# Two attention layers on eight cores: turned blocks in a ring of seven places, and other places for the last unit's heads

### What does this kernel compute?

```python
def layer(h, adj_bias, Wq, Wk, Wv, bv, Wo, bo):        # adj_bias: adj + adj in layer 0, adj in layer 1
    q = (h @ Wq.T).reshape(b, 256, 12, 32)
    k = (h @ Wk.T).reshape(b, 256, 12, 32)
    v = (h @ Wv.T + bv).reshape(b, 256, 12, 32)
    a = jnp.einsum('bqhd,bkhd->bhqk', q, k) * 384 ** -0.5 + adj_bias[:, None]
    a = jnp.where(jnp.all(a == 0, axis=-1, keepdims=True), -jnp.inf, a)
    p = jnp.nan_to_num(jax.nn.softmax(a, axis=-1))
    return jnp.einsum('bhqk,bkhd->bqhd', p, v).reshape(b, 256, 384) @ Wo.T + bo

for l in (0, 1):
    h = jnp.maximum(layernorm(x), 0.0)
    x = x + layer(h, ...)
```

### What does the change do?

`blocks` has seven places of a pair where it had five. Places 0 to 4 serve units with an even number; units with an odd number have their first two pairs in places 5 and 6 and the other three in 2 to 4. So a unit's first two turns wait for the transfers of the unit before the last, and the third turn waits for those of the last. The transfers read places 0 to 4 or 2 to 6, and `weigh_values` finds the pairs in the changed order in `moved`. In the last unit the copied heads go to places 5 and 6, to `late_staging`, to three of the bias tiles and, for head 9 alone, to place 0, so that only head 9 waits for the last transfers; steps 8 to 11 are turned into the four score banks. To make room, layer 1's value weights take the place of layer 0's key weights.

```diff
--- before.py
+++ after.py
@@ -93,9 +93,10 @@
             return ctx.enter_context(nc.semaphore(name))
 
 
-        own_weights = [(0, n) for n in "qkvo"] + [(1, n) for n in "qkv"]
+        own_weights = [(0, n) for n in "qkvo"] + [(1, n) for n in "qk"]
         w_high = {(l, n): sb(f"w_high_{l}{n}", [P, CH, H], F32R) for l, n in own_weights}
         w_low = {(l, n): sb(f"w_low_{l}{n}", [P, CH, H], F32R) for l, n in own_weights}
+        w_high[1, "v"], w_low[1, "v"] = w_high[0, "k"], w_low[0, "k"]
         w_high[1, "o"], w_low[1, "o"] = w_high[0, "q"], w_low[0, "q"]
         v_bias = [sb(f"v_bias{l}", [P, H]) for l in range(2)]
         o_bias = [sb(f"o_bias{l}", [P, H]) for l in range(2)]
@@ -126,7 +127,10 @@
         probT = sb("probT", [P, TURNED, TILES, N])
 
 
-        blocks = sb("blocks", [P, QUADS, MOVED * TILES * TILES * HEAD])
+
+        PLACE = PAIR * TILES * TILES * HEAD
+        FREE_PLACES = 2
+        blocks = sb("blocks", [P, QUADS, (MOVED // PAIR + FREE_PLACES) * PLACE])
         moved = sb("moved", [P, QUADS, MOVED * TILES * TILES * HEAD])
         normed = sb("normed", [P, TILES, H])
 
@@ -237,11 +241,31 @@
 
             return 0 if u.k == LAST else MOVED
 
+        def place_of(u, pair):
+
+            return pair if u.k % 2 == 0 or pair >= FREE_PLACES else pair + MOVED // PAIR
+
+        def first_place(u):
+
+            return FREE_PLACES if u.k % 2 else 0
+
         def probT_of(head):
+
 
             if head >= MOVED:
                 return probT[:, head - MOVED, :, :].rearrange("p a b -> p (a b)")
-            return blocks[:, :, :].rearrange("p a b -> p (a b)")[:, head * TILES * N:(head + 1) * TILES * N]
+            if head < QUADS:
+                return blocks[:, head, MOVED // PAIR * PLACE:(MOVED // PAIR + FREE_PLACES) * PLACE]
+            if head < QUADS + 2:
+                return late_staging[:, (head - QUADS) * TILES * N:(head - QUADS + 1) * TILES * N]
+            if head < QUADS + 5:
+                return bias[head - QUADS - 2][:, :, :].rearrange("p a b -> p (a b)")
+            return blocks[:, 0, 0:TILES * N]
+
+        def bank_of_last(step):
+
+
+            return score_bank[step % GROUP] if step >= 2 * GROUP else misc_bank[BANK_OF["last"][step % 2]]
 
         def wait_moved(engine, u):
 
@@ -340,6 +364,10 @@
 
                 if moved_heads(u) == 0:
                     return
+                if u.k == 0:
+
+                    sync.wait_ge(pool_low_done, 2)
+                places = slice(first_place(u) * PLACE, (first_place(u) + MOVED // PAIR) * PLACE)
 
                 sync.wait_ge(blocks_done, u.count(MOVED // PAIR, MOVED // PAIR))
 
@@ -349,7 +377,7 @@
                         of = 2 * half + n % 2
                         to = 2 * (half ^ crossing) + n // 2
                         sync.dma_start(moved[to * HEAD:(to + 1) * HEAD, of, :],
-                                       blocks[of * HEAD:(of + 1) * HEAD, to, :]
+                                       blocks[of * HEAD:(of + 1) * HEAD, to, places]
                                        ).then_inc(blocks_moved[u.k % 2], 16)
 
             def store(u, i):
@@ -554,7 +582,7 @@
                     name = "qkvo"[u.t]
 
                     act.wait_ge(late_loaded, 16 * (u.t + 1))
-                    if name == "o":
+                    if name in "vo":
 
                         act.wait_ge(qk_ready, CH * B)
                     nc.scalar.activation(w_high[1, name][:, :, :].rearrange("p c o -> p (c o)"), late_staging[:, :],
@@ -616,13 +644,13 @@
                     return
 
                 act.wait_ge(last_turned, step + 1)
-                if step < MOVED:
+                if step == MOVED - 1:
 
                     wait_moved(act, u.before(1))
-                else:
+                if step >= MOVED:
 
                     act.wait_ge(heads_ready, u.before(1).count(PARTS, PARTS))
-                nc.scalar.activation(probT_of(step), misc_bank[BANK_OF["last"][step % 2]][:, :], ACT.Copy
+                nc.scalar.activation(probT_of(step), bank_of_last(step)[:, :], ACT.Copy
                                      ).then_inc(last_copied[0], 1)
 
             def normalise(u, i):
@@ -786,15 +814,18 @@
 
                 dve.wait_ge(exp_done, u.count(2 * HEADS, 4 * pair + 4))
                 if pair == 0:
-                    if u.k > 0:
-
-                        wait_moved(dve, u.before(1))
-                    else:
-
-                        dve.wait_ge(pool_low_done, 2)
-                n = PAIR * TILES * TILES * HEAD
+                    if u.k > 1:
+
+                        wait_moved(dve, u.before(2))
+                    if u.k == 0:
+
+                        dve.wait_ge(pool_low_done, 1)
+                if pair == FREE_PLACES and u.k > 0:
+
+                    wait_moved(dve, u.before(1))
+                place = place_of(u, pair) * PLACE
                 at = (u.k * HEADS + PAIR * pair) % PROB
-                nc.vector.transpose(blocks[:, :, pair * n:(pair + 1) * n].rearrange("p a (b i) -> p b a i", i=HEAD),
+                nc.vector.transpose(blocks[:, :, place:place + PLACE].rearrange("p a (b i) -> p b a i", i=HEAD),
                                     prob[:, at:at + PAIR, :, :].rearrange("p h q (k a i) -> p (h q k) a i", k=TILES, a=QUADS)
                                     ).then_inc(blocks_done, 1)
 
@@ -860,13 +891,13 @@
                     return
 
                 dve.wait_ge(last_turned, step + 1)
-                if step < MOVED:
+                if step == MOVED - 1:
 
                     wait_moved(dve, u.before(1))
-                else:
+                if step >= MOVED:
 
                     dve.wait_ge(heads_ready, u.before(1).count(PARTS, PARTS))
-                nc.vector.tensor_copy(probT_of(step), misc_bank[BANK_OF["last"][step % 2]][:, :]
+                nc.vector.tensor_copy(probT_of(step), bank_of_last(step)[:, :]
                                       ).then_inc(last_copied[1], 1)
 
             def heads_low(u, part):
@@ -1023,8 +1054,9 @@
                     return
 
                 pe.wait_ge(exp_done, u.count(2 * HEADS, 2 * (step + 1)))
-                use_bank(turn_last, u, step)
-                transpose_head(u, step, misc_bank[BANK_OF["last"][step % 2]]).then_inc(last_turned, 1)
+                if step < 2 * GROUP:
+                    use_bank(turn_last, u, step)
+                transpose_head(u, step, bank_of_last(step)).then_inc(last_turned, 1)
 
             def weigh_group(u, g, into):
 
@@ -1032,7 +1064,8 @@
                     blocks_of = moved[:, :, :].rearrange("p a (h q k i) -> p h k q a i", h=MOVED, q=TILES, k=TILES)
                     for a in range(GROUP):
                         h = GROUP * g + a
-                        of = blocks_of[:, h, k, :, :, :] if h < moved_heads(u) else probT_of(h)[:, k * N:(k + 1) * N]
+                        at = ((place_of(u, h // PAIR) - first_place(u)) * PAIR + h % PAIR) if h < MOVED else None
+                        of = blocks_of[:, at, k, :, :, :] if h < moved_heads(u) else probT_of(h)[:, k * N:(k + 1) * N]
                         mm = nc.tensor.matmul(into[a * HEAD:(a + 1) * HEAD, :],
                                               values[u.k % 2][:, k, h * HEAD:(h + 1) * HEAD],
                                               of, start=(k == 0), stop=(k == TILES - 1))
```

### Where does the old version spend its time?

One profiled execution on the slowest core, in us unless ns is written; L12 is line 12 of the kernel. 1 busy time (PEld: TensorE's weight loads), 2 busy tenths in 40 slices (PEclk: granted clock), 3 DMA queues, 4 the chain that ended last, 5 costly groups with the idle time before them and its releaser, 6 DMA issues.

```text
span 232.6 us, 5592 instructions; the slowest of 8 cores (227.3 to 232.6 us)
## 1 busy us (share of the span) xinstructions
PE 195.3 (84%) x1712; PEld 160.9 (69%) x1712; DVE 181.4 (78%) x583; ACT 171.1 (74%) x526; POOL 170.3 (73%) x177
## 2 busy tenths in 40 slices
PE   0396996699899989988999899998999886399865
PEld 0295895696688678876789578876886675267644
DVE  2447699988999699959997899969986998155642
ACT  2716689988899898988888886898798859536240
POOL 1109989879799997998799978896888498608500
PEclk9999798599999999999999999999999999679979
DMA  5998402997389546965489229920993068900101
GB/s 143 250 291 236 109 2 47 228 248 181 103 198 249 125 124 148 256 154 135 100 221 224 50 50 243 238 61 20 237 243 93 3 147 249 281 7 0 49 22 68
DMA packets 18590, 33.93 MB, mean 146 GB/s; under 512 B 3200, under 2 KB 13184, under 8 KB 18560
## 3 DMA queue, kind: packets, MB, share of 16 engines
q1 hardware_dynamic: 18560, 33.57, 55.7%
HBM read 8.13 MB, written 1.57 MB: 42 GB/s over the span
## 4 chain that ended last, share of the span: by engine, by line
PE 23%; DVE 20%; issue 19%; SPq 18%; ACT 10%; DMA 7%; POOL 2%; DVEq 0%; ACTq 0%; POOLq 0%
SPq L351 16%; PE misc_bank L1115 8%; DVE neg L776 7%; DVE blocks L797 7%; DMA moved<-blocks 6%; ACT prob L597 5%; PE misc_bank L1158 5%; PE values_bank L1036 3%; PE misc_bank L1140 3%; DVE headsT L896 2%; PE misc_bank L1006 2%; SPq L305 1%; PE misc_bank L1088 1%; DMA rows<-x 1%; ACT qk L664 1%
## 5 line engine op out<-in xcount | busy, mean ns | idle before, releaser
L597 ACT ACTIVATE prob<-neg,guard 128x256 f32<-128x256 f32 x192 | 95.0, 499 | 3.2 <-DVE blocks L797 2.9
L433 POOL TENSOR_TENSOR half<-neg 128x512 f32<-128x512 f32 x48 | 61.3, 1287 | 14.8 <-DVE guard L776 13.4
L776 DVE CUSTOM_DVE_ANT_0 neg<-score_bank,bias 128x256 f32<-128x256 f32 x192 | 70.1, 413 | 0.7 <-PE score_bank L977 0.5
L797 DVE STREAM_TRANSPOSE blocks<-prob 128x1024 f32<-128x1024 f32 x35 | 41.8, 1223 | 12.7 <-DMA moved<-blocks 12.7
L597 ACT ACTIVATION_READ_ACCUMULATOR prob<-neg,guard 128x1 f32 x192 | 36.6, 191 | 0.0
L442 POOL TENSOR_TENSOR half<-half 128x512 f32<-128x512 f32 x24 | 31.0, 1291 | 0.7
L977 PE MATMUL score_bank<-qk 32*128 32x256 f32 (+1 forms) x408 | 28.2, 315 | 3.2 <-DVE guard L776 3.2
L1036 PE MATMUL values_bank<-moved,values 128*32 128x256 f32 x280 | 22.6, 411 | 9.7 <-DMA moved<-blocks 6.0
L977 PEld LDWEIGHTS score_bank<-qk 32*128 32x128 f32 (+1 forms) x408 | 20.3, 186 | 10.7 <-DVE guard L776 4.5
L1036 PEld LDWEIGHTS values_bank<-moved,values 128*32 128x32 f32 x280 | 9.6, 116 | 18.2 <-DMA moved<-blocks 7.5
L470 POOL TENSOR_TENSOR headsT_low<-headsT,headsT_high 128x512 fp32r<-128x512 f32 (+1 forms) x14 | 14.2, 1017 | 10.3 <-ACT headsT_high L674 10.3
(11 more groups left out here) (106 smaller groups left out, 553.6 us busy)
## 6 DMA issues: line engine op xcount, KB each, us to landing
moved<-blocks SPq DMA_DIRECT2D x112, 160.0 KB, 3.2
qk<-qk SPq DMA_DIRECT2D x28, 128.0 KB, 2.4
qk<-qk SPq DMA_DIRECT2D x28, 64.0 KB, 2.1
rows<-x SPq DMA_DIRECT2D x4, 384.0 KB, 10.3
out<-rows SPq DMA_DIRECT2D x8, 192.0 KB, 2.5
bias<-adj SPq DMA_DIRECT2D x4, 256.0 KB, 11.1
late_staging<-w0q SPq DMA_DIRECT2D x3, 192.0 KB, 5.5
blocks<-w0v SPq DMA_DIRECT2D x1, 576.0 KB, 10.2
```

The costliest lines, as they stand in the source:

```text
L433: nc.gpsimd.tensor_tensor(half[:, step % GROUP:step % GROUP + PAIR, :, :], n[:, :, :, 0:N // 2], n[:, :, :, N // 2:N], ALU.add).then_inc(h ...
L597: nc.scalar.activation(prob[:, (u.k * HEADS + step) % PROB, q, :], neg[:, step % NEG, q, :], ACT.Exp, scale=-1.0, bias=guard[u.k % 2][:, g ...
L776: nc.vector.tensor_tensor_reduce(out=neg[:, step % NEG, q, :], in0=score_bank[step % GROUP][:, q * N:(q + 1) * N], in1=bias[u.t][:, q, :], ...
L797: nc.vector.transpose(blocks[:, :, pair * n:(pair + 1) * n].rearrange("p a (b i) -> p b a i", i=HEAD), prob[:, at:at + PAIR, :, :].rearran ...
```

### How long did it take before?

| what | value |
|---|---|
| time, median of 3 runs (lowest to highest) | 233.23 us (231.96 to 234.85) |
| the profiled execution, its own time | 234.43 us |
| its span on the slowest core (3) | 232.6 us (cores: 227.3 to 232.6) |
| busy: TensorE, VectorE, ScalarE, GpSimd | 195.3, 181.4, 171.1, 170.3 us |
| chain that ended last: issue of the block transfers (line 351) | 16% of the span |
| chain: VectorE's turns (line 797); block transfers until they land | 7%; 6% |
| one turn of a pair, mean | 1223 ns (35 of them) |
| one block transfer, from issue to landing | 3.2 us, median of 112 |

### What did the forecast say?

It took the transfer loop (22.3 us) and the engines' busy times (TensorE 22.61 us) as bounds, expecting 22.9 us per unit. Its sum, 233.2 - 9 - 0.6, was given as about 223.8; forecast 224.2 us, 220.5 to 229.0 in 8 of 10 cases.

### Did it help?

Run time went down by 4.8%.

The changed kernel takes 221.22 us (median, 221.08 to 223.32) against 232.59 us for the kernel before on the same chip: a ratio of 0.9519, 95% interval 0.9427 to 0.9611, 11.4 us less. The mean span of the eight cores, which moves less from run to run than the slowest core, went from 229.1 us (13 runs) to 218.4 us (4 runs).

What follows compares the result with a forecast made beforehand.

Steps and rivals of the forecast that it cites:

- main line: In six units, the first two turns leave the loop through VectorE and the transfer queue: 1.5 us saved each, 9 us.
- The step from 2.1 us to 1.5 us per unit: In six units, VectorE's waits of 2.1 us each were expected to yield 1.5 us each, at 22.9 us per unit.
- new loop of 22.3 us: Per unit: 13.9 us issue and landing, 1.9 TensorE product, 0.7 scaling, 5.8 to the last turn's end; before, 24.4 us.
- The wait of 0 to 0.5 us: Ahead of the first scaling of the heads, VectorE would arrive near 106.1 and still wait this long for TensorE's product.
- the floor: Engines' busy time per unit as a limit close by: TensorE 22.61 us, VectorE 21.75, GpSimd 21.18 of 24.4.
- 0.6 us for the score banks: At the end, four turned heads in score banks remove the 0.6 us in which TensorE waits for copies.
- The earlier first copies: In the last unit, copies that start earlier would mostly wait for other work there; no gain was counted.
- The way to slower: VectorE's writes lengthen running transfers by 2.6 us a unit, the scaling waits 0.5 us longer in six: 236 us; slower 0.03.

### Why was the prediction right in its main line, and where it was not?

**The cause.** Before the change VectorE's first turn of each unit waited for the transfers of the unit before, because both used the same places. That closed a loop: five turns, sixteen transfers issued one after the other and landed, the next five turns. It took 24.5 us per unit. With places that no transfer reads, the first two turns run while the transfers are under way, and the units follow at 22.8 us. Six units make 10.2 us. With this one wait put back and all else of the change kept, the kernel took 231.41 us instead of 221.22 us, and the units stood 24.5 us apart again. With the wait ahead of the second turn it took 224.33 us at 23.3 us per unit, one turn's 1.2 us below 24.5. The rest of the change is small: with the first turn's wait put back, the kernel stands at 0.996 of the kernel before. So the gain was read rightly from one row, a 12.7 us wait of VectorE in six pieces, and from the fact that this wait lay on the loop.

The Trainium skill says in "Perfetto Trace Analysis", section "Optimization Strategy", that the same gap repeating on the engine that should be saturated can mean too little room for the next tile. The trace agrees: VectorE's six gaps of 2.1 us on average were gone with room for four more heads.

**The step from 2.1 us to 1.5 us per unit.** The prediction did not count the whole wait as gain. It reckoned a new loop of 22.3 us, through the landing, TensorE's product, the first scaling and the last three turns, and put the distance from unit to unit, the pace, at 22.9 us for the other engines' sake. The measured pace is 22.8 us. On the slowest core that saved 1.7 us per unit instead of 1.5, because its units had stood 24.5 us apart; over all eight cores the saving is the predicted 1.5 us, from 24.3 to 22.8. The loop itself was sized right: with one product of the value projection and one bias addition left out, so that other engines had slack, the last distance between units was 22.2 us, and issue and landing, product, scaling and the last three turns filled all but 0.2 us of it. The wait of 0 to 0.5 us that the prediction left ahead of the scaling did not show: before the last unit the changed kernel's VectorE never waited there for the product. Why the pace would stop at 22.9 us, above both this loop and TensorE's 22.6 busy microseconds, the prediction did not derive; that this figure fits so closely is in part luck. Its sum has a slip as well: 233.2 - 9 - 0.6 is 223.6 and not 223.8, and the forecast of 224.2 us adds 0.4 us more without a reason. The measured 221.22 us lie 3.0 us below that forecast.

**Where it failed: the floor.** The prediction put the floor under the new pace at the engines' busy times, with TensorE's 22.6 us per unit as the highest. After the change TensorE does make up 56% of the chain. But with 0.9 us less TensorE work per unit the kernel took 221.05 us against 221.22 us, and the chain ran through GpSimd instead; with a bias addition of GpSimd (0.99 us) left out it took 220.81 us, with both left out 220.70 us. On the mean of the eight cores these cuts brought 0.7, 0.9 and 1.4 us, where 0.9 us in each of six units would make 5.4 us. The transfer loop is not what holds the changed kernel's own pace: TensorE waited for landings only twice, 2.2 us in all, and 2.0 us of that in the last one. With both cuts the pace is 22.4 us over the last five distances of the slowest core ((176.41 - 64.27) / 5), against 22.6 us ((179.89 - 66.78) / 5). In the last of these distances the transfer loop's 22.2 us is what is left. In the earlier ones VectorE is busy 22.2 of 22.5 us, but the chain runs mostly through TensorE, and no run cut VectorE's work; so what sets the pace there stays open. Shown is that no single engine was the floor: taking work from one of them, or from two, brought a small part of that work.

**Where it failed: the last unit.** The prediction gave 0.6 us for the score banks, from TensorE's idle time ahead of the turned heads. With the last unit's waits and its two banks alone put back the kernel took 223.15 us, 1.9 us more. The list of waits held 0.6 us, but the start-to-start times held more: with two banks the stretch from the first turned head to the product with the values took 3.8 us, with the score banks 2.7 us, because every second head's turn had to follow a copy of ScalarE (0.61 us). This term was mis-sized by the idle time alone. These 1.1 us are the whole difference on the mean of the eight cores (219.4 against 218.4 us). The other 0.8 us belong to the slowest core, whose granted clock was 0.72 at the very end against 1.00 on the changed kernel's slowest core; the cause of that is open. The earlier first copies were expected to bring little and were not tried alone; right ahead of them VectorE still waited 5.0 us for TensorE's product.

**The way to slower did not happen.** It needed transfers that are 2.6 us longer while VectorE writes beside them. The sixteen issues of a unit took 9.9 to 10.7 us, before 9.9 to 11.9 us, and a transfer's way from issue to landing 3.3 us in the median against 3.2 us.

### What carries over to other kernels?

If an engine that is nearly full waits in every round for transfers that read its last output, the wait may be the visible end of a loop; add up the loop (work, issue, landing, and what must follow it in order) with and without the wait, and let as many steps run ahead as bring it below the busiest engine: here room for two more pairs beside five was enough, and with one turn ahead instead of two 3.1 us of the gain were missing. Behind the opened loop look for the next limits one by one, and do not take the engine that fills the chain for the only one: a cut of 0.9 us per unit in its work gave 0.2 us here, 0.7 us on the mean of the cores, over six units. Size a hand-over between two engines from start to start, not by the idle time that the list of waits shows.

### What did the hardware show besides?

TensorE's product with the last blocks that land can run at half speed. The changed kernel's timeline on core 3:

```profile
193.23 3.64 PE L1069 MATMUL values_bank<-moved,values 128*32 128x256 f32 x32 [1.98 <-DMA moved<-blocks]
```

The same 32 matmuls took 1.93 us in the middle of the kernel, 1.9 times less. There the granted clock was 1.00, and from 193.23 to 196.87 us it was 0.50: these matmuls ran at the lower of its two levels, 1.2 instead of 2.4 GHz, after 5.6 us in which TensorE had done only 2.4 us of work (187.6 to 193.2). The Trainium skill tells of these two levels in "TensorE: Matmul & The Clock Gate", Part 1, as an idle and a busy state; the trace agrees in the two granted clocks, and in the durations with a factor of 1.9.

The wait ahead does not decide it alone. In the kernel before, this product took 3.64 us on all eight cores. In the changed kernel it took 2.92 to 3.64 us on six cores, but 1.93 us on cores 0 and 7, where the granted clock stayed at 1.00, although core 0 had waited 1.88 us for the landing and had done only 2.5 us of work in the 5.6 us before. Where the clock fell the product took 1.0 to 1.7 us longer. Cores 0 and 7 have spans of 215.5 and 216.6 us, core 3 has 221.5 us. Why two cores kept the clock is open.
